# Layer 2 of a four-layer graph stack: attention applied to h before W, its two score columns by dots on VectorE

**Trace summary.** The page is one execution under the profiler, slowest core; times in us unless marked ns, Lnnn a source line. Parts: engine busy times, 40 slices in busy tenths (PEclk is TensorE's granted clock), DMA queues, the critical chain, the costliest instruction groups (busy, mean ns, idle before and its releaser), DMA issues.

```text
span 1476.2 us, 32698 instructions
## 1 busy us (share of the span) xinstructions
PE 1409.3 (95%) x8920; PEld 1268.5 (86%) x8920; DVE 1155.9 (78%) x4237; ACT 1125.7 (76%) x2538; POOL 963.6 (65%) x974
## 2 busy tenths in 40 slices
PE   7799999999999999999999999999999999999985
PEld 5688989888988888988988988988898988898875
DVE  5777787888787888787888787888788788878663
ACT  4467877877877887778887788887787787787765
POOL 4556666766766766766766766676766676766634
PEclk9799999999999999999999999999999999999998
DMA  3010011111011111111111101111101111101001
GB/s 122 22 37 22 23 51 51 49 36 45 27 44 50 50 36 43 37 34 50 50 43 36 50 21 50 50 43 36 50 21 50 50 44 34 50 23 48 29 29 50
DMA packets 75374, 62.06 MB, mean 42 GB/s; under 512 B 3013, under 2 KB 70985, under 8 KB 75338
## 3 DMA queue, kind: packets, MB, share of 16 engines
q1 hardware_dynamic: 75338, 61.63, 13.3%
HBM read 36.45 MB, written 16.78 MB: 36 GB/s over the span
## 4 chain that ended last, share of the span: by engine, by line
PE 82%; DVE 8%; issue 7%; ACT 1%; DMA 0%; DVEq 0%; POOL 0%; POOLq 0%; ACTq 0%; SPq 0%
PE ps L352 36%; PE ps L337 20%; PE ps L356 18%; PE ps L459 6%; DVE q L1503 2%; PE ps L405 2%; DVE p L1495 1%; DVE qmax L1515 1%; DVE pT L1531 1%; DVE yT_lo L1248 1%; DVE pT L1509 1%; DVE stats L1339 0%; DVE rz L1526 0%; PE ps L619 0%; DMA x_in<-in_x 0%
## 5 line engine op out<-in xcount | busy, mean ns | idle before, releaser
L782 ACT ACTIVATE p<-ps,rs 128x512 f32<-128x512 f32 (+1 forms) x256 | 148.1, 592 | 122.4 <-PE ps L356 93.9
L1126 POOL TENSOR_TENSOR x3n<-p,x 128x512 f32<-128x512 f32 x64 | 82.1, 1282 | 195.3 <-ACT p L859 144.3
L1066 POOL TENSOR_TENSOR rs<-var_e,neg_half 128x4 f32<-128x4 f32 x160 | 165.2, 1032 | 25.6 <-POOL var_e L1064 5.8
L1086 POOL TENSOR_TENSOR hT_lo<-hT,hT_hi 128x512 fp32r<-128x512 f32 x126 | 161.8, 1303 | 22.1 <-ACT hT_hi L801 22.1
L352 PE MATMUL ps<-wl_hi,h2T_hi 128*128 128x258 f32 (+1 forms) x512 | 149.0, 372 | 1.2 <-DVE h2T_lo L1252 0.8
L891 ACT ACTIVATE h<-x,nmean 128x256 f32<-128x256 f32 x256 | 116.4, 504 | 23.5 <-DVE nmean L1358 23.4
L352 PE MATMUL ps<-wl_lo,h2T_hi 128*128 128x258 f32 (+1 forms) x512 | 132.4, 340 | 0.0
L337 PE MATMUL ps<-p,alT 128*128 128x256 f32 (+1 forms) x512 | 131.8, 380 | 0.0
L356 PE MATMUL ps<-wl_hi,h2T_lo 128*128 128x258 f32 (+1 forms) x512 | 131.7, 339 | 0.0
L459 PE MATMUL ps<-ident,h 128*128 128x128 f32 x768 | 112.3, 275 | 6.1 <-ACT h L891 5.1
L1339 DVE BATCH_NORM_STATS2 stats<-x 128x6 f32<-128x256 f32 x256 | 109.1, 426 | 6.7
(11 more groups left out here) (178 smaller groups left out, 4522.7 us busy)
## 6 DMA issues: line engine op xcount, KB each, us to landing
x_in<-in_x SPq DMA_DIRECT2D x32, 512.0 KB, 4.1
out_x<-x SPq DMA_DIRECT2D x32, 512.0 KB, 3.1
adj_f<-in_adjT SPq DMA_DIRECT2D x32, 256.0 KB, 2.8
adj_m<-in_adjT SPq DMA_DIRECT2D x32, 256.0 KB, 2.8
adj_l<-adj_m SPq DMA_DIRECT2D x32, 256.0 KB, 2.3
vqk<-in_l_wk SPq DMA_DIRECT2D x3, 256.0 KB, 5.2
x<-in_w2T SPq DMA_DIRECT2D x1, 512.0 KB, 6.0
x<-in_w1T SPq DMA_DIRECT2D x1, 512.0 KB, 6.8
```

The lines of the kernel that those rows point to most:

```text
L782: return act.activation(dst, src, ACT.Copy, scale=scale)
L1066: pool.tensor_tensor(rs[:, layer, :], var_e[:, layer, :], neg_half[:], ALU.pow).then_inc(done, G)
L1086: pool.tensor_tensor(hTs[1][:, hc, :], hT[:, hc, :], hTs[0][:, hc, :], ALU.subtract).then_inc(S["hT_lo"], 1)
```

**Starting point.**

| | value |
|---|---|
| median time | 1477.46 us |
| profiled execution | 1478.2 us, span 1476.2 us |
| PE busy | 1409.3 us (95%) |
| PEld busy | 1268.5 us (86%) |
| DVE busy | 1155.9 us (78%) |
| ACT busy | 1125.7 us (76%) |
| POOL busy | 963.6 us (65%) |
| mean granted TensorE clock | 0.986 |
| chain of waits, PE's share | 82% |
| chain of waits, DVE's share | 8% |

**Task.**

```python
h = jnp.maximum(_layernorm(x, axis=-1), 0.0)
x = x + _L1_gnn_ref(h, adj, L1_gnn_W, L1_gnn_a)

def _L1_gnn_ref(hidden_state, adjacent_matrix, W, a):
    Wh = jnp.einsum('bsi,io->bso', hidden_state, W)
    Wh1 = Wh @ a[:OUT_F, :]
    Wh2 = Wh @ a[OUT_F:, :]
    e = Wh1 + jnp.swapaxes(Wh2, 1, 2)
    e = jax.nn.leaky_relu(e, negative_slope=ALPHA)
    attention = jnp.where(adjacent_matrix > 0.5, e, NEG_INF)
    attention = jax.nn.softmax(attention, axis=1)
    h_prime = jnp.einsum('bst,bto->bso', attention, Wh)
    return jax.nn.elu(h_prime)
```

**Change tried.** The softmax weights are applied to h, giving (attention h) transposed directly as the product's output, and W follows as the split product. The two score columns are dots of h with rows W a, which are made once in the opening. For them ScalarE writes a second copy of h into PSUM (`centre_logits`), and VectorE takes eight dots a round. The logits stay in PSUM; the leaky step is a scaled copy on ScalarE and a maximum on VectorE. The layer norm's scale rs is multiplied into the softmax's reciprocal. The order of work on each engine, the PSUM banks and the opening are other ones, and part of layer 2's end (`front_att` 2 and 3, `elu_exp` 1) moves into the next round.

```diff
-            def front_h1(r, b):
-                transposes(S["h1_ready"], r.front, "h1", S["h1T_ready"], b)
-            def front_wh(r, g):
-                split_product(bank("wh", g)[:, 0:D + 2], lambda a, c: h1Ts[a][:, g, c, :],
-                              lambda b, c: wl1s[b][:, c, :], KC,
-                              0, (S["h1T_lo"], r.front(2 * (g // 2) + 2))).then_inc(S["wh_ready"], 1)
+            def front_mix(r, b):
+                for g in (2 * b, 2 * b + 1):
+                    pe.wait_ge(S["h1_ready"], r.front(g + 1))
+                    pe.wait_ge(S["pT_scaled"], r.front(g + 1))
+                    for c in range(KC):
+                        at = ((g % 2) * KC + c) * P
+                        last = product(bank("yA", b)[:, at:at + P], lambda k: h1r[:, g, c * P:(c + 1) * P],
+                                       lambda k: pT[:, g, :], 1)
+                    last.then_inc(S["h1T_ready"], 1)
             def front_att(r, g):
-                product(bank_pair("att", g), lambda c: pT[:, g, :],
-                        lambda c: wh[:, g, :], 1).then_inc(S["att_ready"], 1)
+                split_product(bank_pair("att", g), lambda a, c: h1Ts[a][:, g, c, :], lambda b, c: wl1s[b][:, c, :], KC,
+                              0, (S["h1T_lo"], r.front(2 * (g // 2) + 2))).then_inc(S["att_ready"], 1)
...
-            def keep_wh(r, g):
-                act.wait_ge(S["wh12_ready"], r.front(G))
-                scaled(wh[:, g, :], bank("wh", g)[:, 0:D], rs[:, 1, g:g + 1]).then_inc(S["wh_kept"], 1)
+            def leaky_part(r, b):
+                act.wait_ge(S["q_ready"], r.front(2 * b + 2))
+                scaled(pT[:, 2 * b:2 * b + 2, :], logits(b), SLOPE).then_inc(S["qs_ready"], 2)
+            def centre_logits(r, b):
+                centre(1, x1, bank("hp", b).rearrange("p (g d) -> p g d", g=2), b, r.front, S["nm1_ready"], S["hp_ready"], 2 * b)
...
-                    dve.scalar_tensor_tensor(q[:, g, :], bank("b1")[:, g * C:(g + 1) * C], wh12[:, g, 1:2], pen[:, g, :],
-                                             ALU.add, ALU.add).then_inc(S["q_ready"], 1)
+                    row = logits(b)[:, g % 2, :]
+                    dve.scalar_tensor_tensor(row, row, wh12[:, g, 1:2], pen[:, g, :], ALU.add, ALU.add).then_inc(S["q_ready"], 1)
             def front_leaky(r, b):
-                dve.scalar_tensor_tensor(pT[:, s, :], q[:, s, :], SLOPE, q[:, s, :], ALU.mult,
-                                         ALU.max).then_inc(S["lz"], 2)
+                dve.wait_ge(S["qs_ready"], r.front(2 * b + 2))
+                dve.tensor_tensor(pT[:, 2 * b:2 * b + 2, :], logits(b), pT[:, 2 * b:2 * b + 2, :],
+                                  ALU.max).then_inc(S["lz"], 2)
+            def front_dots(r, b):
+                dve.wait_ge(S["hp_ready"], r.front(2 * b + 2))
+                for g in (2 * b, 2 * b + 1):
+                    for k, done in enumerate((S["dot_a"], S["dots_ready"])):
+                        if g > 0:
+                            dve.wait_ge(done, r.front(g))
+                        dve.tensor_tensor_reduce(prod[:, k, :], va[:, k * D:(k + 1) * D],
+                                                 bank("hp", b)[:, (g % 2) * D:(g % 2 + 1) * D], 1.0, 0.0, ALU.mult,
+                                                 ALU.add, wh12r[:, g, k:k + 1]).then_inc(done, 1)
...
-                dve.reciprocal(rz[:, s], zsum[:, s]).then_inc(S["rz_ready"], 2)
+                dve.reciprocal(rz[:, s], zsum[:, s]).then_inc(S["rz_a"], 2)
+                dve.wait_ge(S["rz_a"], r.front(2 * b + 2))
+                dve.tensor_tensor(rz[:, s], rz[:, s], rs[:, 1, s], ALU.mult).then_inc(S["rz_ready"], 2)
```

TensorE's order in the second half of a round, as the new `body` has it:

```diff
+                    next_d(r)
+                    late_h3(r, 1)
+                    late_vqk(r, 0)
+                    mid_ap(r, 0)
+                    late_vqk(r, 1)
+                    mid_ap(r, 1)
+                    front_b1(r)
+                    mid_ap(r, 2)
+                    mid_ap(r, 3)
+                    late_vqk(r, 2)
+                    next_y(r, 0)
+                    late_vqk(r, 3)
+                    next_y(r, 1)
+                    mid_az(r, 0)
+                    mid_az(r, 1)
+                    mid_az(r, 2)
+                    mid_az(r, 3)
+                    front_mix(r, 0)
+                    late_ak(r)
+                    front_mix(r, 1)
+                    front_att(r, 0)
+                    front_att(r, 1)
```

More of the change, by code:

```diff
@@ L158, in gnn_stack @@
         rz = sb("rz", G)
-        wh = sb("wh", G, D)
+        h1r = sb("h1r", G, D)
+        va = sb("va", 2 * D)
+        wh12r = sb("wh12r", G, 2)
         el = sb("el", G, D)
@@ L223, in gnn_stack @@
         S = {n: sem(n) for n in names}
[L225 to L228, removed]
+        BANK = {"u": (3, 0, 2, 3), "y": (0, 3), "s": (1, 2), "d": (7,), "c2": (4, 6), "b1": (1, 2), "att": (5, 4),
[3 rows of a table added]
         def bank(name, k=0):
@@ L234, in bank_pair, with logits @@
             return ps[:, BANK[name][g // 2], (g % 2) * D:(g % 2 + 1) * D]
+        def logits(b):
+            return bank("b1", b)[:, 0:2 * C].rearrange("p (g c) -> p g c", g=2)
         def four(name):
@@ L293, in load_x @@
                 wait(sp, S["h0_ready"], r.front(G))
-                if not r.steady and r.i in (0, 1, 2, 3,):
-                    wait(sp, S["xb_ready"], r.front(G))
+                wait(sp, S["xb_ready"], r.front(G))
                 sp.dma_start(x_in[:], group(x, r.i + 1)).then_inc(S["x_loaded"], 16)
@@ L302, in hand_adj @@
             def hand_adj(r):
-                wait(sp, S["ak_ready"], r.late(G))
+                if not r.steady and r.i in (GROUPS - 2, GROUPS - 1, GROUPS,):
+                    wait(sp, S["ak_ready"], r.late(G))
                 sp.dma_start(adj_l[:], adj_m[:]).then_inc(S["adj_l_loaded"], 16)
@@ L314, in body @@
                     load_x(r)
+                if past.has_tail:
+                    store(past)
+                if r.has_next:
+                    load_adj(r)
                 if past.has_mid:
@@ L383, in first_rows, with third_rows, bias_rows @@
                 spread_rows(ps[:, 5, :], raw_rows[:, 0:2 * D]).then_inc(S["a_spread"], 1)
-            def second_rows(r):
[L386 to L390, removed]
-            def next_s(r, b):
[L393 to L397, removed]
+            def third_rows(r):
+                pe.wait_ge(S["dotted"], 2 * KC)
+                for k in range(2):
+                    for c in range(KC):
+                        last = spread(ps[:, 5, (k * KC + c) * P:(k * KC + c + 1) * P], att_cols[:, c, k:k + 1])
+                last.then_inc(S["va_spread"], 1)
+            def second_rows(r):
+                pe.wait_ge(S["x1_ready"], r.front(G))
+                spread_rows(ps[:, 6, :], raw_rows[:, 2 * D:4 * D]).then_inc(S["aw_spread"], 1)
+            def bias_rows(r):
+                pe.wait_ge(S["hT_hi"], r.front(2))
+                spread_rows(ps[:, 7, 0:D], raw_bk).then_inc(S["aw_spread"], 1)
+                spread_rows(ps[:, 7, D:2 * D], raw_bv).then_inc(S["aw_spread"], 1)
+            def next_s(r, b):
                 for g in (2 * b, 2 * b + 1):
@@ L414, in next_y @@
                 if c == 0:
-                    wait(pe, S["wh_kept"], r.front(1))
+                    wait(pe, S["vqk_copied"], r.late(2))
                 elif c == 1:
-                    wait(pe, S["wh_kept"], r.front(2))
+                    wait(pe, S["z1_ready"], r.mid(1))
                 pe.wait_ge(S["gt_ready"], r.next(G))
@@ L427, in front_w1 @@
                     pe.wait_ge(S["w1_ready"], 1)
[L428 to L431, removed]
+                if hc == 0:
+                    wait(pe, S["yT_lo"], r.front(G))
                 elif hc == 3:
-                    if not r.steady and r.i == 0:
-                        wait(pe, S["hT_hi"], r.front(1))
+                    wait(pe, S["hT_hi"], r.front(1))
                 pe.wait_ge(S["yT_copied"], r.front(G))
@@ L441, in late_h3 @@
                 if b == 0:
-                    wait(pe, S["p2_copied"], r.mid(3))
+                    wait(pe, S["p2_copied"], r.mid(1))
+                elif b == 1:
+                    if not r.steady and r.i == GROUPS - 1:
+                        wait(pe, S["x1_ready"], r.front(G))
+                    if not r.steady and r.i == GROUPS:
+                        wait(pe, S["p10_copied"], r.mid(1))
                 transposes(S["h3_ready"], r.late, "h3", S["h3T_ready"], b)
             def mid_h2(r, b):
+                if b == 1:
+                    wait(pe, S["h2T_lo"], r.mid(2))
                 transposes(S["h2_ready"], r.mid, "h2", S["h2T_ready"], b)
-            def front_h1(r, b):
[L449 to L452, removed]
-                transposes(S["h1_ready"], r.front, "h1", S["h1T_ready"], b)
             def transposes(h_ready, value, name, ready, b):
@@ L465, in mid_p2 @@
                     pe.wait_ge(S["weights_lo"], 4)
[L466 to L469, removed]
```

(238 more changed lines are left out.)

390 lines of the change are left out of this document (143 added, 247 removed), and 3 rows, old and new, of the table BANK.

**Effect.** New time over old: 0.9835, so faster.

The kernel after takes 1452.85 us (median of four runs, 1450.98 to 1453.24) against 1477.68 us beside it: a ratio of 0.9835, 95% interval [0.9823, 0.9848], or 24.8 us (1.65%) less. The profiled execution has a span of 1450.9 us.

What follows compares the result with a forecast made beforehand. TensorE was taken to bound the steady rounds, busy 430.93 of 438.80 us. From 1477 us, minus 28 for transposes, minus 24 for the pT wait, plus 15 for new waits, came 1440 us, range 1418 to 1472.

Steps and rivals of the forecast that it cites:

- Eight transposes fewer are worth 28 us: TensorE, layer 2: the transposes of h go, 0.87 us per block of eight, in 32 groups about 28 us less.
- The mix (softmax weights times h) in 16 narrow matmuls costs nothing extra: TensorE, layer 2: eight matmuls of 128 columns take 1.05 us against 1.97 us for eight of 256, so no added time.
- The wait for pT goes: TensorE's stall for the scaled softmax weights, 0.75 us each round, up to 24 us in all: most of it should go.
- the two reasons given: For the stall's end: four az products between logits and mix, and the leaky step, 2.07 us from SBUF, reading PSUM.
- VectorE stays below TensorE, at 38.5 of 42 us: Eight dots and a read-out add near 3.7 us a round; less the faster leaky step, VectorE rises from 35.6 us.
- 15 us are given back to waits, and the opening is even: Allowance of 15 us for waits as the chain must fit behind p10, h3 and vqk work; new opening costs nothing.
- the chain from the residual by the dots to the logits: Layer 2's sequence residual, moments, h, dots, columns, logits; if late, TensorE waits about 2.5 us a round, near 1500 us.

**Why the prediction was right on the direction and short on what is given back.**

The main cause of the 24.8 us: TensorE, which sets the pace of a steady round before and after, lost eight transposes a round, and its wait for the softmax weights went because more of its own work now lies ahead of them. Together that is some 55 us; some 30 us of it were given back, a third of them in one wait for a tiny VectorE operation. The forecast was 1440 us with a range of 1418 to 1472; the time is 1452.85 us. The gain of 1.65% is less than 2%; counted as "the same" by that bar, it is an outcome to which the forecast gave a chance of 0.04 only.

- *Eight transposes fewer are worth 28 us.* Held, though four of the eight in the block that gave the price were layer 4's. In the kernel before, making the same transposes twice cost 26.5 us (1477.3 to 1503.8 us). In the kernel after, eight more of them cost 11.5 us, because half filled a wait; with that wait taken away first, 21.2 us.
- *The mix (softmax weights times h) in 16 narrow matmuls costs nothing extra.* Nearly: over ten rounds its start-to-start time, up to whatever follows each block, sums to 1.76 us a round, where the eight wide ones took 1.61 us, 5 us in all.
- *The wait for pT goes.* Held: 0.75 us of idle a round, 0.91 us with the start-up behind it (717.99, where the next matmul was due, to 718.90), 29 us over 32 rounds. But of the two reasons given, more work of TensorE in between and a leaky step from PSUM, only the first carries it. From the logits' spread to the first scaled weights the softmax chain takes 6.4 us after (699.31 to 705.7), against 6.0 us before (712.71 to 718.7): the quicker leaky step, 2.07 us of VectorE down to 0.84 us, is eaten by the hop to ScalarE and by other work between the steps. What the old leaky step would have cost in the new order, no run shows. What covers the wait is the order: with four products of layer 3 (az) put behind the first half of the mix the kernel takes 1496.7 us and TensorE waits 1.12 us for pT in a round.
- *VectorE stays below TensorE, at 38.5 of 42 us.* Held in the main: 39.3 of 42.9 us. Dots cut to a quarter took 47.8 us from VectorE and 18.8 us from the time, and what a steady round gained was the wait for the score columns alone, so VectorE does not set the pace by its sum.
- *15 us are given back to waits, and the opening is even.* This is the step that was mis-sized: some 30 us were given back. The forecast looked at the chain from the residual by the dots to the logits, but has no term for the scaling of the two score columns, 0.17 us in the kernel before. It now has both inputs in SBUF and lasts 1.03 us, until GpSimd's running operation ends; TensorE waits 0.46 us a round for it. With the dots' results left in PSUM it took 0.17 us again and the kernel 1442.5 us, 10.3 us less. Two more parts are read from the trace alone: from the start of layer 1's sums of squares (ps<-mean_w,sq) to the matmuls behind them 1.11 us pass in a round where 0.81 us did, part of it a wait for ScalarE's copy of p (0.16 us as the trace shows it), near 10 us in all; and some 9 us were lost outside the steady rounds, in the opening, the first rounds and the end.

Per round the pieces sum up: -0.84 us (all transposes, 2.40 to 1.56 us) -0.96 us (wait for pT, on the matmuls ahead of it) +0.46 us (wait for the columns) +0.30 us (behind the sums of squares) +0.15 us (mix) = -0.89 us, against 43.96 - 42.89 = 1.07 us measured. The rest is small gaps where blocks of different kinds meet, moved by the new order; the largest stands at layer 1's product, whose first passes (ps<-yT_hi,w_hi) took 2.13 us a round from start to start and take 1.85 us.

The opening was not tried by itself. The windows show the granted clock at 0.77 between 40 and 84 us, where it was 0.82, and TensorE busy 34.04 us instead of 37.53 us. In that stretch it waits 3.09 us for the columns, 2.38 us for pT and 1.96 us for the low part of yT, with no other layer's work to fill them, and half of the product with W stands one round later. But the kernel before waited there too, 4.1 us for the low part of yT and 3.0 us for z, so these waits do not give the loss. How the 9 us split among opening, first rounds and end, and what caused them, stays open.

**What to carry to other kernels.**

Price a removed TensorE operation by its start-to-start time, and check that no wait behind it would swallow the gain: eight transposes a round were worth 26.5, 21.2 or 11.5 us by what stood behind them. When an operand of VectorE moves from PSUM to SBUF, look again at even the smallest VectorE operation on the chain, and at what GpSimd runs at that moment. A wait on a long chain is best closed by putting independent work of the waiting engine ahead of it.

**What the runs showed of the hardware.**

A VectorE operation of 128x8 elements with both inputs in SBUF lasted 1.03 us in the median and ended 0.02 to 0.03 us after GpSimd's operation of 128x512 elements; with one input in PSUM it lasted 0.17 us while GpSimd ran the same pair of operations. The Trainium skill, "SBUF — State Buffer", section "SBUF: two separate sides", states that a VectorE operation with two SBUF inputs and a GpSimd operation that reads SBUF take a shared port pair as an exclusive lock for the whole instruction; the two measured cases agree with it.

The leaky step of the kernel before shows the same. With both inputs read from SBUF it took anything from 0.41 to 1.51 us, and each of the 60 executions (of 64) that were longer than 0.5 us ended 0.28 us after the GpSimd operation that was running when it began; the maximum of the kernel after, with one input in PSUM, is 0.43 us (minimum, median, maximum in ns):

```profile
L1509 DVE SCALAR_TENSOR_TENSOR pT<-q x64: 411/807/1514, 55.3 to 1416.9; 128x256 f32<-128x256 f32 x64
L1503 DVE TENSOR_TENSOR pT<-ps,pT x64: 411/424/427, 54.6 to 1389.6; 128x256 f32<-128x256 f32 x64
```

So the change took this stretch from one operation of the chain and gave it to another.

Operations with one SBUF input and an SBUF output were stretched too: the negated mean of 128x2 elements, in the kernel before and after:

```profile
L1358 DVE TENSOR_SCALAR nmean<-mv x192: 168/170/782, 44.9 to 1455.3; 128x2 f32<-128x2 f32 x192
L1353 DVE TENSOR_SCALAR nmean<-mv x192: 168/422/1269, 43.6 to 1430.6; 128x2 f32<-128x2 f32 x192
```

Longer than 0.2 us were 28 of the 192 before and 120 after, and each of these ended 0.02 to 0.03 us after the GpSimd operation that was running when it began. The same section of the Trainium skill names VectorE's two-port modes as a second case of the lock; that this operation ran in one is shown by no run here. A dot that leaves its sum in PSUM took 0.38 us from start to start, one that leaves it in SBUF 0.34 us.
